# Relation stage of a two-layer graph network: tile numbers by one register load, inverse degrees in three 16-bit pieces, weights on ScalarE, and another tile order in grouping

**Profile.** The page is one execution under the profiler, slowest core; times in us unless marked ns, Lnnn a source line. Parts: engine busy times, 40 slices in busy tenths (PEclk is TensorE's granted clock), DMA queues, the critical chain, the costliest instruction groups (busy, mean ns, idle before and its releaser), DMA issues. The chain is left out here.

```text
span 4564.8 us, 88454 instructions
## 1 busy us (share of the span) xinstructions
PE 3800.3 (83%) x20766; PEld 2978.1 (65%) x20767; DVE 2945.1 (65%) x7579; ACT 1173.4 (26%) x3609; POOL 2499.1 (55%) x2953
## 2 busy tenths in 40 slices
PE   0299993999999999999199999997888788877776
PEld 0166662999999999999044444445666666666665
DVE  9978775778778787776733433335555555555554
ACT  0011110556556565555022222210000000000000
POOL 0067664777777777775033333336755555555552
PEclk9999999999889898988599999996666666666666
DMA  3111112444444444447323333333322222222225
GB/s 107 29 18 19 19 17 45 102 100 101 101 102 99 101 101 100 102 101 81 97 127 130 130 129 129 129 129 92 96 80 80 79 77 80 80 80 80 80 80 93
DMA packets 175776, 401.69 MB, mean 88 GB/s; under 512 B 76126, under 2 KB 106037, under 8 KB 169302
## 3 DMA queue, kind: packets, MB, share of 16 engines
q0 software_dynamic: 126336, 254.22, 24.0%
q1 hardware_dynamic: 49238, 145.51, 8.2%
HBM read 277.27 MB, written 122.20 MB: 88 GB/s over the span
## 5 line engine op out<-in xcount | busy, mean ns | idle before, releaser
L906 POOL DMA_INDIRECT arena<-wh_table,idx_ring x1024 | 1039.0, 1015 | 361.7 <-issue 299.6
L1321 POOL DMA_INDIRECT arena<-rel_table,slot_idx x880 | 838.4, 953 | 577.2 <-PE rA L1362 412.3
L1362 PE MATMUL rA<-arena 128*128 128x256 f32 x1760 | 731.7, 589 | 0.6 <-DVE X L1408 0.4
L1408 DVE TENSOR_TENSOR X<-X,rA 128x256 f32 x880 | 370.5, 421 | 531.4 <-PE rA L1362 310.3
L1280 PE MATMUL qH<-arena,hT 128*128 128x512 f32 x1568 | 687.5, 596 | 0.0
L924 ACT ACTIVATE arena<-arena,expo 128x128 f32<-128x128 bf16 x2048 | 623.1, 390 | 2.4 <-DVE expo L1051 2.4
L1144 POOL TENSOR_TENSOR inv_deg<-inv_deg,arena 128x16 f32 x880 | 261.4, 297 | 647.4 <-POOL inv_deg L1144 427.6
L1351 PE MATMUL rE<-inv_deg,arena 128*128 x1760 | 418.1, 323 | 229.5 <-issue 220.2
L984 PE MATMUL pA<-arena 128*128 128x129 f32 x4096 | 580.5, 300 | 0.9 <-ACT arena L924 0.9
L1362 PEld LDWEIGHTS rA<-arena 128*128 128x128 f32 x1760 | 504.8, 300 | 102.6 <-DVE X L1408 1.3
L365 POOL DMA_INDIRECT records<-arena x156 | 358.1, 2295 | 381.3 <-ACT arena L406 335.3
(11 more groups left out here) (226 smaller groups left out, 4818.6 us busy)
## 6 DMA issues: line engine op xcount, KB each, us to landing
rel_table<-arena SPq DMA_DIRECT2D x49, 2048.0 KB, 6.2
arena<-wh_table,idx_ring POOLq DMA_INDIRECT x1024
arena<-rel_table,slot_idx POOLq DMA_INDIRECT x880
wh_table<-proj SPq DMA_DIRECT2D x49, 130.0 KB, 1.9
arena<-wh_table SPq DMA_DIRECT2D x49, 130.0 KB, 2.1
X<-in_x SPq DMA_DIRECT2D x1, 6144.0 KB
out<-X SPq DMA_DIRECT2D x1, 6144.0 KB
arena<-in_L_gnn_W_r SPq DMA_DIRECT2D x2, 2048.0 KB
```

What stands on the lines that cost most here:

```text
L906: g.indirect_dma_start(G[sl][:, c, :], None, wh_table, bass.IndirectOffsetOnAxis(ap=idx_ring[sl][:, c:c + 1], axis=0)).then_inc(got[sl], 16)
L1321: g.indirect_dma_start(G1[k % RING][:, c, :], None, rel_table, bass.IndirectOffsetOnAxis(ap=slot_idx[1][:, k, c:c + 1], axis=0)).then_inc( ...
L1362: pe.matmul(qA[c][:, 0:DIM], W1[sl][:, c, :], G1[k.slot(RING)][:, c, :], start=True, stop=True).then_inc(agg1, 1)
L1408: v.tensor_tensor(x, x, qA[c][:, 0:DIM], ALU.add).then_inc(add1, 1)
```

**Starting point.**

- median of 3 runs: 4564.4 us (4561.82 to 4566.25)
- the profiled execution: own time, span: 4566.75 us, 4564.8 us
- busy share of the span: PE 83%, PEld 65%, DVE 65%, ACT 26%, POOL 55%
- DMA: 401.69 MB, mean 88 GB/s
- 3700 to 4100 us (relation stage): PE, DVE, ACT, POOL busy: 319.59, 228.06, 35.83, 227.44 us
- the same stretch: granted TensorE clock, as a share of full speed: 0.65
- 400 to 550 us (grouping): PE, DVE, ACT, POOL busy: 140.01, 127.80, 24.53, 103.94 us
- the same stretch: granted clock: 1.00
- ScalarE activations of 128x128 in the attention stage (L924), x2048: 623.1 us, mean of one 390 ns

**Computes.**

```python
h = relu(layernorm(x)); x = x + gat(h, src, dst)      # 2 heads of 128
h = relu(layernorm(x))
deg = zeros((16, N)).at[edge_type, dst].add(1.0)
deg = maximum(deg, 1.0)
h_all = einsum('nd,rdo->rno', h, W_r)
msg = h_all[edge_type, src] / deg[edge_type, dst][:, None]
x = x + segment_sum(msg, dst) + h @ W0.T + b
```

**Modification.** In the relation stage the numbers of a quad's four tiles are read by one register load on TensorE and by one on VectorE, instead of four each. The inverse degrees are split beforehand into three bf16 pieces whose sum is the fp32 value, so that the product with the transposed one-hot has bf16 operands and 48 columns instead of fp32 operands and 16. VectorE's multiplication and sum over the relation have 48 columns for a block instead of 16. The weighted one-hot is no longer made by VectorE in one operation of 128x128 a block: ScalarE makes the distance |column - place| and then relu(w - w*distance), two operations a block; VectorE negates the weights. TensorE waits for W1 block by block instead of quad by quad. In grouping, the transposes of a tile and its projection now have half a compaction between them, and ScalarE's order follows.

```diff
-        for t in range(LN * i, LN * i + LN):            # TensorE, grouping
-            for lag, fn in ((0, transpose_h), (1, project)):
-                if 0 <= t - lag < TILES:
-                    fn(t - lag)
-        if i >= 2:
-            compaction(i - 2)
+        for h in range(LN):
+            t = LN * i + h
+            if t < TILES:
+                transpose_h(t)
+            if i >= 2:
+                compaction(i - 2, h)
+            if t < TILES:
+                project(t)
...
+    t = LN * i                                          # ScalarE, grouping
+    if i < ALLB:
+        move_ranks(i)
+    tile(t + 1, norm)
+    tile(t, move_hT, move_proj)
+    tile(t + 2, norm)
+    tile(t + 1, move_hT)
+    if i >= 2:
+        move_packed(i - 2)
+    tile(t + 1, move_proj)
...
+    chain(v.tensor_scalar(slot_loc[:, :, :], slot_loc[:, :, :], -1.0, None, ALU.mult))
...
-    v.reciprocal(inv_deg[:, :, :], inv_deg[:, :, :])
+    v.reciprocal(inv_deg[:, :, :], inv_deg[:, :, :]).then_inc(deg_done, 1)
+    for i in range(PIECES):
+        v.wait_ge(deg_done, 2 + 2 * i)
+        v.tensor_copy(inv_part[:, :, i, :], inv_deg[:, :, :]).then_inc(deg_done, 1)
+        v.wait_ge(deg_done, 3 + 2 * i)
+        if i + 1 < PIECES:
+            v.tensor_tensor(inv_deg[:, :, :], inv_deg[:, :, :], inv_part[:, :, i, :], ALU.subtract).then_inc(deg_done, 1)
...
+    def block_tiles(eng, k):
+        _, tiles = nc.values_load_multi_w_load_instructions(
+            gtile[1][0:1, bass.ds(k.v * SUB, SUB)], engines=(eng,), min_val=0, max_val=TILES - 1,
+            skip_runtime_bounds_check_because="...")
+        return tiles
...
+    def distance(k):                                    # ScalarE
+        if k.past(2):
+            act.wait_ge(w1_done, (k.v - 1) * SUB)
+        for c in range(SUB):
+            act.activation(away[k.slot(2)][:, c, :], iota[:, :], ACT.Abs, bias=slot_loc[:, bass.ds(k.v, 1), c]).then_inc(away_done, 1)
+    def weigh(k):
+        act.wait_ge(w_neg, k.v + 1)
+        act.wait_ge(away_done, (k.v + 1) * SUB)
+        if k.past(2):
+            act.wait_ge(agg1, (k.v - 1) * SUB)
+        for c in range(SUB):
+            act.activation(W1[k.slot(2)][:, c, :], away[k.slot(2)][:, c, :], ACT.Relu,
+                           bias=wt[k.slot(2)][:, c:c + 1], scale=wt_n[k.slot(2)][:, c:c + 1]).then_inc(w1_done, 1)
+    repeat(act, QUADS[1], RING, [(2, move), (3, distance), (4, weigh)])
...
-        for c in range(SUB):                            # TensorE, expand
-            b = pe.value_load(gtile[1][0:1, bass.ds(k.v * SUB + c, 1)], min_val=0, max_val=TILES - 1)
-            last = pe.matmul(qE[sl][:, c * RELS:(c + 1) * RELS], OT1[sl][:, c, :],
-                             inv_deg[:, bass.ds(b, 1), :].rearrange("p t r -> p (t r)"), start=True, stop=True)
+        for c, b in enumerate(block_tiles(mybir.EngineType.PE, k)):
+            w = PIECES * RELS
+            last = pe.matmul(qE[sl][:, c * w:(c + 1) * w], OT1[sl][:, c, :],
+                             inv_part[:, bass.ds(b, 1), :, :].rearrange("p t i r -> p (t i r)"), start=True, stop=True)
...
-        pe.wait_ge(w1_done, k.v + 1)
         pe.wait_ge(got1[k.slot(RING)], (k.round + 1) * (16 * SUB))
         for c in range(SUB):
             if k.past(1):
                 pe.wait_ge(add1, k.v * SUB + (c - SUB + 1))
+            pe.wait_ge(w1_done, k.v * SUB + (c + 1))
...
-    def weigh(k):                                       # VectorE
-        v.wait_ge(w_sum, k.v + 1)
-        if k.past(2):
-            v.wait_ge(agg1, (k.v - 1) * SUB)
-        for c in range(SUB):
-            last = v.tensor_scalar(W1[k.slot(2)][:, c, :], iota[:, :], slot_loc[:, bass.ds(k.v, 1), c], wt[k.slot(2)][:, c:c + 1], ALU.is_equal, ALU.mult)
-        last.then_inc(w1_done, 1)
+    def negate(k):
+        v.wait_ge(w_sum, k.v + 1)
+        v.tensor_scalar(wt_n[k.slot(2)], wt[k.slot(2)], -1.0, None, ALU.mult).then_inc(w_neg, 1)
...
-            b = v.value_load(gtile[1][0:1, bass.ds(k.v * SUB + c, 1)], min_val=0, max_val=TILES - 1)
+            if c == 0:
+                here[:] = block_tiles(mybir.EngineType.DVE, k)
+            b = here[c]
...
-    repeat(v, QUADS[1], RING, [(4, weigh), (5, add(0)), (1, hots1), (5, add(1)), (3, pick), (1, rel_hots), (5, add(2)), (3, pick_sum), (5, add(3))])
+    repeat(v, QUADS[1], RING, [(5, add(0)), (1, hots1), (5, add(1)), (3, pick), (1, rel_hots), (5, add(2)), (3, pick_sum), (5, add(3)), (3, negate)])
```

More of the change, by code:

```diff
@@ L61 @@
 UNROLL = 4
+PIECES = 3
 PADLOC = 1000.0
@@ L408, in move_packed, with tile @@
                         last.then_inc(staged, 1)
+                    def tile(t, *steps):
+                        for fn in steps:
+                            if t < TILES:
+                                fn(t)
+                    tile(0, norm)
                     for i in range(ALLB + 2):
+                        t = LN * i
                         if i < ALLB:
                             move_ranks(i)
-                        for t in range(LN * i, LN * i + LN):
-                            for lag, fn in ((0, norm), (1, move_hT), (2, move_proj)):
-                                if 0 <= t - lag < TILES:
-                                    fn(t - lag)
+                        tile(t + 1, norm)
+                        tile(t, move_hT, move_proj)
+                        tile(t + 2, norm)
+                        tile(t + 1, move_hT)
                         if i >= 2:
                             move_packed(i - 2)
+                        tile(t + 1, move_proj)
                 def layernorm_stats(v):
@@ L727, in rank_edges, with compaction @@
                         last.then_inc(rank_ps, 1)
-                    def compaction(i):
-                        pe.wait_ge(values, 2 * i + 2)
-                        if i >= 2:
-                            pe.wait_ge(staged, i - 1)
-                        n = BCOL // 2
[L734 to L742, removed]
+                    def compaction(i, h):
+                        if h == 0:
+                            pe.wait_ge(values, 2 * i + 2)
+                            if i >= 2:
+                                pe.wait_ge(staged, i - 1)
+                        n = BCOL // 2
+                        pe.wait_ge(lo_hots, 2 * i + h + 1)
+                        for c in range(CPB):
+                            for t in range(n):
+                                if t % SPB // 2 == c:
+                                    last = pe.matmul(pC[i % 2][c][:, 0:2 * HI].rearrange("p (f h) -> p f h", f=2), lo_hot[h][:, :, t],
+                                                     hi_val[i % 2][:, :, :, h * n + t], start=(h == 0 and t == c * SPB // 2),
+                                                     stop=(h == 1 and t // SPB == n // SPB - 1 and t % 2 == 1))
+                        last.then_inc(compact, 1)
                     def transpose_h(t):
@@ L777, in build @@
         inv_deg = sb("inv_deg", [P, TILES, RELS])
+        inv_part = sb("inv_part", [P, TILES, PIECES, RELS], BF16)
         carve = Carve()
@@ L1300, in build @@
         rhot = [carve([SUB, RELS]) for _ in range(4)]
-        rprod = [carve([SUB, RELS]) for _ in range(2)]
-        OT1 = [carve([SUB, P]) for _ in range(2)]
+        rprod = [carve([SUB, PIECES * RELS]) for _ in range(2)]
+        OT1 = [carve([SUB, P], BF16) for _ in range(2)]
+        away = [carve([SUB, P]) for _ in range(2)]
         W1 = [carve([SUB, P]) for _ in range(2)]
         wt = [carve([SUB]) for _ in range(2)]
+        wt_n = [carve([SUB]) for _ in range(2)]
         with ExitStack() as ps:
@@ L1310, in build @@
                 "hot1", "hotT", "ot1", "deg_ex", "rhot1", "w_prod", "w_sum", "w1_done", "agg1", "add1"))
+            away_done, w_neg = sem("away_done"), sem("w_neg")
             got1 = [sem(f"got1{i}") for i in range(RING)]
+            def block_tiles(eng, k):
+                _, tiles = nc.values_load_multi_w_load_instructions(
+                    gtile[1][0:1, bass.ds(k.v * SUB, SUB)], engines=(eng,), min_val=0, max_val=TILES - 1,
+                    skip_runtime_bounds_check_because="a tile's number counts the tiles that start at or in front of the block, less one")
+                return tiles
             out_done = sem("out_done")
@@ L1330, in move @@
                         act.activation(OT1[k.slot(2)], qX[k.slot(2)][:, :, :], ACT.Copy).then_inc(ot1, 1)
-                    repeat(act, QUADS[1], RING, [(2, move)])
+                    def distance(k):
[12 more added lines that the diff above has]
+                    repeat(act, QUADS[1], RING, [(2, move), (3, distance), (4, weigh)])
                 @block.tensor
@@ L1384, in pick @@
                             v.wait_ge(w_sum, k.v - 1)
-                        v.tensor_tensor(rprod[sl], rhot[k.slot(4)], qE[sl][:, 0:SUB * RELS].rearrange("p (c r) -> p c r", r=RELS), ALU.mult).then_inc(w_prod, 1)
+                        four = [P, SUB, PIECES, RELS]
```

(17 more changed lines are left out.)

**Estimate beforehand.** The prediction took GpSimd's gathers to become the relation stage's limit, at 5.15 us a quad. Sum: 4564 - 330 (stage) + 15 (its start and end) + 4 (pieces) - 25 (grouping) = 4228 us, range 4170 to 4300.

**Effect.** The kernel now needs 7.6% less time.

The changed kernel takes 4216.11 us (median of 4 runs, 4214.19 to 4222.5) against 4564.9 us before (median of 4): ratio 0.9239, 95% interval 0.9223 to 0.9255, so 348.8 us less. The profiled execution has a span of 4212.5 us.

The account below looks back on a forecast made before the run.

Parts of the forecast that it names:

- TensorE sets the old pace: Relation stage before: TensorE sets 6.65 us a quad: aggregation 3.35, inverse-degree product 1.9, transposes 0.5, idle 1.1 us.
- The product takes 1.9 us a quad and can fall to 0.5 us: Relation stage, TensorE: four bf16 matmuls of 48 columns replace the 1.9 us inverse-degree product, at about 0.5 us a quad.
- the 1.1 us idle before it are the four loads, which can fall to 0.5 us: Relation stage, TensorE: 1.1 us idle before the product read as four register loads; one load takes some 0.5 us.
- TensorE will need about 4.8 us a quad: Relation stage: aggregation and transposes stay at about 3.9 us; with product and one load, about 4.8 us a quad.
- GpSimd becomes the limit at 1.25 us a block; 5.15 us a quad: Relation stage: gathers of 0.95 us plus 0.30 us between them give 5.0 us a quad; 5.15 us taken.
- the 0.15 us for engines getting in one another's way: Relation stage: 5.15 us a quad taken instead of GpSimd's 5.0, as three engines would stand within 10%.
- The stage saves 330 us less 15 us at its ends: Relation stage: 220 x 1.5 = 330 us saved, less about 15 us as a full ring no longer hides start and end.
- VectorE stays near 4.5 us a quad, ScalarE below 4 us: Relation stage: VectorE loses W1 and three loads, gains wider picks, near 4.5 us; ScalarE's eight activations and copy, below 4 us.
- The pieces cost about 4 us ahead of the stage: Ahead of the relation stage: five added operations of 784 columns for the pieces cost about 4 us.
- In grouping the hidden copy saves 25 us, as VectorE is at 85%: Grouping: half a compaction hides TensorE's 40.2 us wait for the transposed tile's copy; 25 us saved, VectorE at 85%.
- Other side: ScalarE's weights arrive late in every quad, 4580 us: Relation stage rival: ScalarE's chain reaches TensorE late every quad; quad 6.8 us, kernel 4580 us; chance of slower 0.03.

**Why the prediction was right, and where its sizes were off.**

The prediction was 4228 us, range 4170 to 4300; the time is 4216.11 us. The main cause is the register loads between TensorE's small products: replacing the four loads of a quad (four blocks of 128 edges) by one, on TensorE and VectorE, and nothing else, takes 4565.8 us to 4254.5 us, 311.3 us less. The new order in grouping, alone, gives 36.4 us. Together that is 347.7 us, and the whole change gives 348.8 us. The other two parts, the three bf16 pieces and ScalarE's weights, add nothing that was resolved: the pieces alone took the kernel before to 4561.3 us, and with the weights back on VectorE the changed kernel took 4220.2 us. The total came out closer than its terms, as told below.

**TensorE sets the old pace.** Right. The old quad took 6.65 us, TensorE never waited at the aggregation, and GpSimd waited for TensorE for 261.4 us of 800 us. (The four terms given for TensorE, namely aggregation, product, transposes and idle time, add up to 6.85 us, 0.2 us more than the quad they were to fill.)

**The product takes 1.9 us a quad and can fall to 0.5 us, and the 1.1 us idle before it are the four loads, which can fall to 0.5 us.** The sum of the two nearly held: 3.0 us became 0.6 us in the changed kernel, against 1.0 us forecast. The split did not. With the pieces alone and all loads kept, the matmul of one block fell from 0.39 to 0.19 us, yet product and idle time together only from 3.0 to 2.7 us, and the kernel took 4561.3 us (ratio 0.999). With one load and the fp32 product kept they fell to 1.3 us. At the start of the stage the distance from one product to the next was the same 0.76 to 0.80 us with a matmul of 0.60 us and with one of 0.22 us; later it was mostly 0.87 to 0.90 us. So the load with the steps up to the product sets the distance, and the matmul runs inside that time; the "issue" gap shows only what the matmul does not cover. The Trainium skill, "DMA: Bandwidth & Descriptors", section "Latency and other measured facts", gives a tensor_load a floor of about 600 ns; these distances lie above that, and the runs do not part the load from the steps around it.

**TensorE will need about 4.8 us a quad, close behind GpSimd.** Too much. In the changed kernel it waits for others for 183 of 600 us, which leaves 3.5 us a quad, and with a fourth of the gathers left out the whole quad took 3.76 us. The forecast kept the aggregation at its old 3.35 us; it took 2.75 us (326.8 us over 119 quads), since the granted clock rose from 0.65 to 0.82. This cost the prediction nothing only because GpSimd was the limit.

**GpSimd becomes the limit at 1.25 us a block; 5.15 us a quad.** Right, and shown: with a fourth of the gathers left out the kernel fell a further 290 us, to 3926 us, while all other engines did the same work, and the gathers still started every 1.253 us. The quad is 5.05 us, so the 0.15 us for engines getting in one another's way was 0.1 us too much. The others did not stand within 10% of it, as forecast, but at about 3.5 us each.

**The stage saves 330 us less 15 us at its ends, 315 us.** The total is 315 us by the traces, and that is luck: two errors of 22 us cancel. At 6.65 and 5.05 us a quad, 220 quads save 352 us, and the ends gave back 37 us. They did so at the start and not in the drain. The old kernel issued 157 gathers in its first 207 us, about 33 more than at its later pace, as the ring was still empty; the new one has no such head start. So the time from the first to the last gather fell by 293.3 us only, and the drain behind it shortened by 21.7 us, from 39.7 to 18.0 us; that fits a ring that is no longer full ahead of TensorE.

**What GpSimd spends on a gather** does not look like the transfer itself: in the changed kernel the DMA engines are busy at a share of 0.35 while POOL is busy at 0.76. The Trainium skill, "Perfetto Trace Analysis", section "DMA Instruction — SWDGE (GPSIMD)", says that such an instruction's time in the profile ends when its descriptors are written, not when the data has moved. The trace agrees: the fourth gather of the stage is over at 3061.10 us, and the aggregation that waits for its rows starts at 3062.94 us, released by the DMA. A gather of fewer rows or shorter ones was not tried.

**VectorE stays near 4.5 us a quad, ScalarE below 4 us.** ScalarE's rows add up to 3.5 us, as forecast; VectorE's do too, 1 us below the forecast. Neither mattered: with the weights back on VectorE the changed kernel took 4220.2 us. What did matter on VectorE was its share of the loads: with one load on TensorE alone the kernel took 4321.7 us, 67 us more than with both, as VectorE's one-hots came late (TensorE waited 98.4 us in 550 us for them). The prediction named these three loads and gave them no price.

**The pieces cost about 4 us ahead of the stage.** Five passes of 0.97 to 0.98 us; from the start of the reciprocal to the first gather it is 5.3 us longer than before.

**In grouping the hidden copy saves 25 us, as VectorE is at 85%.** This is the term that was off with nothing to offset it: 36.4 us with that part alone. VectorE's 85% was not a ceiling close by. It had itself waited 91.7 us for TensorE's compaction, and those waits fell to 21.5 us; over 200 to 650 us TensorE's busy time went from 406 to 430 us and VectorE's from 364 to 394 us.

**Other side: ScalarE's weights arrive late in every quad, 4580 us.** Did not happen. TensorE's matmuls do wait 94.7 us in 600 us for them, but with one gather of four left out TensorE's weight loads wait 1.6 us in 550 us for ScalarE and its matmuls not at all, at a quad of 3.76 us: those waits were slack that the gathers leave.

**What to carry to other kernels.**

Where a register load stands in front of every small matmul, read the distance from one to the next, not the idle gap: here it was 0.8 to 0.9 us, and halving the matmul brought 0.1% of the kernel. Load the numbers of a whole group at once, on every engine that indexes with them. Once the gathers set the stage (1.25 us for each of 128 rows here), moving work between the other engines changes nothing, as the weights' move from VectorE to ScalarE did not; leaving out a fourth of the gathers gave 290 us at once.

**What the runs showed of the hardware.**

TensorE's granted clock moved without any change to its matmuls. In the relation stage it was 0.65 in the kernel before and 0.82 with one register load a quad and the same matmuls. In the changed kernel it was 0.82 too, with the gathers as the limit and TensorE waiting up to 2.5 us at a time at the aggregation. With one gather of four left out it was 0.99 to 1.00; no wait of the matmuls was longer than 1.2 us there, and the busy share was no higher (77%, against 80% in the kernel before). Eight records of the aggregation took 1.99 us at one level and 3.6 us at the other; in the changed kernel the two alternate. The Trainium skill, "TensorE: Matmul & The Clock Gate", section "Part 1: The HAM clock gate (the "warmup" mystery)", says that there are only two levels, 1.2 and 2.4 GHz; the two durations fit that, and 0.82 is then a mix of both. In the changed kernel a higher clock should bring little, since TensorE waits for the gathers anyway; that was not tried, and neither was what exactly raised the clock.

Gathers took 968 and 973 ns in the mean in the two kernels in which VectorE was busier (one register load alone, 427 of 600 us; the changed kernel with the weights back on VectorE, 444 of 600 us) against 964 ns in the changed one (345 of 600 us); first to last gather then took 1121 and 1122 us against 1116 us. VectorE's busy share does not explain it: with one gather of four left out VectorE was as busy (410 of 550 us), and a gather took 950 ns. The cause stays open.
